# A macaron block on one core: attention's step in a new order, and the stages on both sides of it overlapped

## The diff under test

In attention's step, ScalarE norms the next batch first and the expert rows only after the first exponential, and copies the output before the turned rows. TensorE turns and multiplies attention's output in bank `gb` ahead of the value projections. VectorE adds the result right after the choice, then assigns places, and takes the far maximum last; the gates, the far reciprocal, the tags and all scatters of a batch move into the next step. In front of attention the empty step -2 goes, and batch 1 is gathered after the first roots. Behind it step B + 1 goes: the last batch is routed on all engines within tiles 1 to 5 of the second feed-forward, its rows are scattered in tiles 8 to 14, the first 21 tiles take rows of 14 batches only, and results have four buffers in place of two. Helpers that are only split or get another bank are left out here.

```diff
--- before.py
+++ after.py
@@ -41,9 +41,13 @@
-    PHASES = (tuple(W[0] * TOPK * (g + 1) // SH - E + 1 for g in range(UNITS[0] - 1)) + (TILES,), (W[1] * TOPK * (UNITS[1] - 1) // SH - E + 1, TILES))
+    PHASES = (tuple(W[0] * TOPK * (g + 1) // SH - E + 1 for g in range(UNITS[0] - 1)) + (TILES,), (W[1] * TOPK * (UNITS[1] - 2) // SH - E + 1, TILES))
...
-    PAD_AT, TABLE_AT, REACHED_AT = (2, 4), ({0: 2, 4: 3}, {1: 1}), 32
+    PLACED_BY = (UNITS[1] - 2, UNITS[1])
+    TURN_AT, RATE_AT, PLACE_AT = 2, 3, 4
+    ROWS_AT = {1: (2, 0), 2: (2, 1), 4: (2, 2), 5: (2, 3), 8: (1, 0), 10: (1, 1), 12: (1, 2), 14: (1, 3)}
+    PAD_AT, TABLE_AT, REACHED_AT = (2, 8), ({0: 2, 4: 3}, {6: 1}), 32
+    YB = 4
@@ -314,7 +318,7 @@
             def some(i):
...
-            for i in range(-2, B + 2):
+            for i in range(-1, B + 1):
...
         def par(i, odd):
@@ -410,7 +418,7 @@
                         else:
-                            n = UNITS[1] - len(PHASES[1]) + p + 1
+                            n = PLACED_BY[p]
@@ -554,12 +562,18 @@
+                if i == -1:
+                    for k in range(TOPK):
+                        gather(1, k)
                 if 0 <= i - 3:
-                    scatter(1, i - 3, 1 - par(i, odd), LATE, 4)
+                    scatter(1, i - 3, 1 - par(i, odd), 0, LATE)
...
+                if 0 <= i - 3:
+                    scatter(1, i - 3, 1 - par(i, odd), LATE, 4)
+                if finish:
...
-                if route:
-                    scatter(1, i - 2, par(i, odd), 0, LATE)
             def merge(b, u):
@@ -706,7 +718,10 @@
             def tile_step(t, u, left):
-                scatter_results(t, u)
+                scatter_results(t, t % YB)
+                if t in ROWS_AT:
+                    back, n = ROWS_AT[t]
+                    scatter(1, B - back, (B - back) % 2, n, n + 1)
...
-            scatter(1, B - 1, (B - 1) % 2, LATE, 4)
+            roots(B + 1, False, True)
@@ -743,18 +758,25 @@
             def attention_step(i, odd, fetch, project, middle, finish, route):
...
+                if 0 <= i - 3:
+                    tag_rows(i - 3, 1 - par(i, odd))
                 if finish:
+                    act.wait_ge(g_chain, i)
+                    nc.scalar.activation(g_prob[:, :], g_exp[:, :], ACT.Identity, scale=g_rec[:, 0:1]
+                                         ).then_inc(p0_done, 1)
+                if project or route:
+                    act.wait_ge(rstd_done, i + 2)
+                if project:
+                    norm_attention(b)
+                if finish:
+                    act.wait_ge(o_full, i)
+                    nc.scalar.copy(o_sb[:, :], ob[:, 0:MT_AT + NM]).then_inc(ob_done, 1)
...
-                if project or route:
-                    norms(i, par(i, odd), project, route)
...
-                if finish:
-                    act.wait_ge(o_full, i)
-                    nc.scalar.copy(o_sb[:, :], ob[:, 0:MT_AT + NM]).then_inc(ob_done, 1)
...
+                if route:
+                    norm_experts(i - 2, par(i, odd))
@@ -772,47 +796,44 @@
-                    twin(i - 2, par(i, odd))
...
+                if finish:
+                    turned_output(i)
+                if project:
...
+                if route:
+                    route_e(1, i - 2, par(i, odd))
+                    twin(i - 2, par(i, odd))
...
-                if route:
-                    route_e(1, i - 2, par(i, odd))
-                    tag_rows(i - 2, par(i, odd))
-                if middle:
-                    act.wait_ge(g_chain, i + 1)
-                    nc.scalar.activation(g_prob[:, :], g_exp[:, :], ACT.Identity, scale=g_rec[:, 0:1]
-                                         ).then_inc(p0_done, 1)
-                if finish and not project:
-                    turned_output(i)
             def weights(i, h):
...
@@ -827,15 +848,13 @@
-                if finish:
-                    turned_output(b - 1)
             def turned_output(i):
...
-                nc.scalar.copy(atT[:, 1:S], pj[0][:, 1:S])
-                nc.scalar.copy(atT[:, 0:1], pj[0][:, S:S + 1]).then_inc(atT_done, 1)
+                nc.scalar.copy(atT[:, 1:S], gb[:, 1:S])
+                nc.scalar.copy(atT[:, 0:1], gb[:, S:S + 1]).then_inc(atT_done, 1)
@@ -869,6 +888,20 @@
+            def last_batch(t, u):
...
+                m, at = B - 1, (B - 1) % 2
+                if t == TURN_AT - 1:
+                    act.wait_ge(rstd_done, m + 4)
+                    norm_experts(m, at)
+                elif t == TURN_AT:
+                    route_x(1, m, at, spare(u))
+                    twin(m, at)
+                elif t == PLACE_AT:
+                    route_e(1, m, at)
+                elif t == PLACE_AT + 1:
+                    tag_rows(m, at)
             def relu(ffn, t, u):
...
+                    if ffn == 1:
+                        last_batch(t, u)
...
+                if ffn == 1:
+                    tag_rows(B - 2, B % 2)
@@ -1072,12 +1109,16 @@
-                if i == B + 1:
+                if 0 <= i - 3:
+                    gates(1, i - 3, 1 - par(i, odd))
+                if finish:
+                    dve.wait_ge(gexp_done, i)
+                    nc.vector.reciprocal(g_rec[:, :], g_sum[:, :]).then_inc(g_chain, 1)
+                if i == B:
...
-                if middle:
...
+                if finish:
+                    dve.wait_ge(wo_full, i)
+                    xr = xres[:, bass.ds((i - 1) * NT_B, NT_B), :]
+                    nc.vector.tensor_tensor(xr, xr, gb[:, 0:S].rearrange("p (t d) -> p t d", t=NT_B),
+                                            ALU.add).then_inc(res_done, 1)
+                if route:
+                    assign(1, i - 2, par(i, odd), ob[:, PX_AT:PX_AT + (W[1] + 1) * E])
...
-                if route:
-                    assign(1, i - 2, par(i, odd), ob[:, PX_AT:PX_AT + (W[1] + 1) * E])
-                    gates(1, i - 2, par(i, odd))
-                if middle:
-                    dve.wait_ge(gexp_done, i + 1)
-                    nc.vector.reciprocal(g_rec[:, :], g_sum[:, :]).then_inc(g_chain, 1)
-                if finish:
-                    dve.wait_ge(wo_full, i)
-                    xr = xres[:, bass.ds((i - 1) * NT_B, NT_B), :]
-                    nc.vector.tensor_tensor(xr, xr, pj[1][:, 0:S].rearrange("p (t d) -> p t d", t=NT_B),
-                                            ALU.add).then_inc(res_done, 1)
             def choose(ffn, m, u, logits):
@@ -1318,17 +1355,19 @@
             def result(ffn, t, u):
...
-                wait_some(dve, stored[u] if ffn else rows_stored[u], (t - u) * (16 if ffn else 8))
                 if ffn == 0:
+                    wait_some(dve, rows_stored[u], (t - u) * 8)
...
+                a = t % YB
+                wait_some(dve, stored[a], (t // YB) * 32)
...
@@ -1338,7 +1377,15 @@
+                    if ffn == 1 and t == RATE_AT:
+                        choose(1, B - 1, (B - 1) % 2, spare(u)[:, 0:W[1] * E])
+                    if ffn == 1 and t == PLACE_AT:
+                        assign(1, B - 1, (B - 1) % 2, spare(u)[:, 0:(W[1] + 1) * E])
...
+                    if ffn == 1 and t == PLACE_AT:
+                        gates(1, B - 1, (B - 1) % 2)
+                        count_tiles(1, 1)
+                        end_of_rows(1)
...
+                if ffn == 1:
+                    norms(B + 1, (B + 1) % 2, False, True)
+                    gates(1, B - 2, B % 2)
@@ -1471,15 +1517,17 @@
+                    turn_far(i - 1)
...
-                    if not (isinstance(b, int) and b < 3):
-                        pe.wait_ge(atT_done, b - 2)
...
+                if finish:
+                    far_values(i - 1, 1 - par(i, odd))
+                if project:
...
-                if project:
-                    project_slots(b, range(7, 9), middle, route)
...
-                    if project:
-                        pe.wait_ge(vb_done, b + 1)
-                    elif not (isinstance(i, int) and i < 2):
-                        pe.wait_ge(atT_done, i - 1)
                     for t in range(NT_B):
-                        nc.tensor.transpose(pj[0][:, t * P:(t + 1) * P], att[:, t, :], ident[:, :])
-                    nc.tensor.matmul(pj[0][:, S:S + 1], g_out[:, :], ones[0:NH, :], start=True, stop=True
+                        nc.tensor.transpose(gb[:, t * P:(t + 1) * P], att[:, t, :], ident[:, :])
+                    nc.tensor.matmul(gb[:, S:S + 1], g_out[:, :], ones[0:NH, :], start=True, stop=True
...
+                if project:
+                    project_slots(b, range(7, 8), middle, route)
+                if finish:
+                    pe.wait_ge(atT_done, i)
+                    for t in range(NT_B):
+                        last = nc.tensor.matmul(gb[:, t * D:(t + 1) * D], atT[:, t * P:(t + 1) * P], woT[:, :],
+                                                start=True, stop=True)
+                    last.then_inc(wo_full, 1)
+                if project:
```

(118 more changed lines are left out.)

1 line of the change is left out of this document (removed).

## The program it belongs to

```python
x = x + 0.5 * ffn(layernorm(x))
x = x + attn(layernorm(x))
x = x + 0.5 * ffn(layernorm(x))

def attn(x):
    q, k, v = (split_heads(x @ W.T) for W in (Wq, Wk, Wv))
    s = where(abs(i - j) <= 16 or i == 0 or j == 0, q @ k.T * 8 ** -0.5, -inf)
    return merge_heads(softmax(s) @ v) @ Wo.T

def ffn(x):                              # dense in the reference
    logits = x @ Wr + br
    gate = softmax(where(in_top_2(logits), logits, -inf))
    y = einsum('teh,ehd->ted', relu(einsum('td,edh->teh', x, W1) + b1), W2) + b2
    return einsum('ted,te->td', y, gate)
```

## Baseline

| | |
|---|---|
| median of 3 runs | 738.23 us (734.72 to 740.07) |
| the profiled execution | 732.91 us, span 731.2 us |
| busy, of the span | PE 77%, DVE 74%, POOL 55%, ACT 45% |
| chain that ended last | PE 46%, DVE 24%, ACT 9%, POOL 8%, issue 6%, DMA 4% |
| 290 to 560 us (attention) | PE 209.96, DVE 216.68, ACT 143.24, POOL 169.72 us busy of 270; granted TensorE clock 0.94 |
| 560 to 575 us (start of the second tiles) | PE 9.90, DVE 8.08 us busy of 15; granted TensorE clock 0.59 |
| 575 to 590 us (the tiles running) | PE 13.82, DVE 12.23 us busy of 15; granted TensorE clock 1.00 |

### Its profile

How to read it: one execution, slowest core, us unless ns; L and a number is a source line. 1 busy time by engine, 2 the same in 40 slices (tenths; PEclk the granted TensorE clock), 3 DMA queues, 4 the chain that set the end, 5 groups by cost and what they waited for, 6 DMA issues and landing times.

```text
span 731.2 us, 25603 instructions
## 1 busy us (share of the span) xinstructions
PE 562.3 (77%) x9812; PEld 464.0 (63%) x9828; DVE 539.0 (74%) x1576; ACT 329.5 (45%) x821; POOL 402.0 (55%) x667
## 2 busy tenths in 40 slices
PE   2567999999827788878787878888762999999900
PEld 2435789999715666666666666666651798888800
DVE  6899777777518768888888887888846777777734
ACT  1233445555315555555566555555531455555400
POOL 3477778800063546776666666665544466565610
PEclk9865899999958999999999999999965899999965
DMA  7521463333210001100101000110000343333256
GB/s 226 163 61 58 122 177 103 89 88 88 61 36 17 13 13 33 32 29 28 32 27 29 28 26 26 32 32 19 14 20 24 106 122 89 89 87 79 66 169 191
DMA packets 65946, 50.12 MB, mean 69 GB/s; under 512 B 7996, under 2 KB 59452, under 8 KB 65830
## 3 DMA queue, kind: packets, MB, share of 16 engines
q1 hardware_dynamic: 57190, 30.70, 15.3%
q0 software_dynamic: 8640, 17.78, 7.6%
HBM read 25.28 MB, written 23.15 MB: 66 GB/s over the span
## 4 chain that ended last, share of the span: by engine, by line
PE 46%; DVE 24%; ACT 9%; POOL 8%; issue 6%; DMA 4%; SPq 2%; POOLq 0%; DVEq 0%; ACTq 0%
PE psum L1668 5%; PE psum L1690 5%; DVE w1f L1036 5%; PE psum L1670 5%; PE psum L1669 4%; PE psum L1691 4%; PE psum L1689 4%; PE psum L1579 3%; PE psum L1605 3%; ACT vbd L822 2%; PE psum L1657 2%; ACT w1f L799 2%; DMA xn<-result_rows 2%; POOL v_root L618 2%; PE psum L1544 1%
## 5 line engine op out<-in xcount | busy, mean ns | idle before, releaser
L1314 DVE SCALAR_TENSOR_TENSOR rl<-psum,rh 128x512 f16<-128x512 f32 x156 | 104.5, 689 | 39.5 <-ACT rh L877 38.9
L1691 PE MATMUL psum<-w2h,rl 128*128 x624 | 115.6, 219 | 0.0
L1690 PE MATMUL psum<-w2l,rh 128*128 x624 | 115.5, 219 | 0.0
L1689 PE MATMUL psum<-w2h,rh 128*128 x624 | 112.9, 219 | 0.0
L877 ACT ACTIVATE rh<-psum 128x512 f16<-128x512 f32 x156 | 93.2, 597 | 40.5 <-PE psum L1670 36.1
L705 POOL DMA_INDIRECT result_rows<-ysb,y_row x78 | 74.7, 958 | 52.5 <-DVE ysb L1331 39.4
L1668 PE MATMUL psum<-gh,w1h 128*128 128x256 f16 x312 | 87.3, 280 | 4.7 <-DVE gl L1309 4.0
L647 POOL DMA_INDIRECT dispatch_rows<-xn,slot_i x64 | 64.1, 1001 | 42.7 <-ACT xn L863 30.2
L1669 PE MATMUL psum<-gl,w1h 128*128 128x256 f16 x312 | 86.8, 278 | 0.0
L1670 PE MATMUL psum<-gh,w1l 128*128 128x256 f16 x312 | 86.6, 278 | 0.0
L658 POOL DMA_INDIRECT xn<-expert_rows,y_at_i x64 | 62.4, 975 | 32.0 <-DMA expert_rows<-ysb 17.0
(11 more groups left out here) (271 smaller groups left out, 1400.8 us busy)
## 6 DMA issues: line engine op xcount, KB each, us to landing
xg<-dispatch_rows SPq DMA_DIRECT2D x39, 130.0 KB
xg<-first_rows SPq DMA_DIRECT2D x39, 128.0 KB
expert_rows<-ysb SPq DMA_DIRECT2D x39, 128.0 KB, 2.0
xn<-result_rows SPq DMA_DIRECT2D x32, 128.0 KB, 2.8
xres<-in_L_attn_x_dram SPq DMA_DIRECT2D x4, 512.0 KB, 6.1
w1f<-in_L_ffn_W_dram SPq DMA_DIRECT2D x1, 2048.0 KB, 9.3
out_dram<-xres SPq DMA_DIRECT2D x4, 512.0 KB, 3.5
result_rows<-ysb,y_row POOLq DMA_INDIRECT x78
```

The costliest lines, as they stand in the source:

```text
L1314: nc.vector.scalar_tensor_tensor(out=rl[:, u, 2 * h:2 * h + 2, :].rearrange("p j s -> p (j s)"), in0=z[2 * u + h], scalar=0.0, in1=rh[:, u ...
L1689: nc.tensor.matmul(o, rh[:, u, j, a], wh, start=False, stop=False)
L1690: nc.tensor.matmul(o, rh[:, u, j, a], wl, start=False, stop=False)
L1691: last = nc.tensor.matmul(o, rl[:, u, j, a], wh, start=False, stop=(j == HC - 1))
```

## A guess before measuring

No engine is full in attention; two chains closing at almost the same moment bound a step of about 20.1 us, and TensorE's sets the new one. Sum: 738.2 - 15 - 11 + 3 - 0.5, about 715 us, range 703 to 727.

## Timing with the edit

Change in run time: -4.6%.

The changed kernel takes 703.62 us (median of 4 runs, 701.02 to 703.92) against 736.48 us of the kernel before in the same comparison (734.65 to 740.07): ratio 0.954, 95% interval 0.9492 to 0.9589. The profiled executions stand closer, 732.91 and 703.83 us, spans 731.2 and 702.1.

The account below looks back on a forecast made before the run.

Parts of the forecast that it names:

- two chains: Attention step: VectorE, GpSimd's roots and the norms; TensorE's scores and weighted values. Both must shrink, by 2.0 and about 1.0 us.
- TensorE's chain: Attention step, scores and weighted values: about 1.0 us shorter, sets the step, 15 us over 15 steps.
- The two terms: TensorE in attention's step: scores start some 0.6 us sooner; o_sb's copy (0.35 us) runs while TensorE turns the next rows.
- the one put at nothing: TensorE, from the mask to the turn of the next rows: the prediction's sum counts no saving there.
- The given-back part: Slower side: norm ahead of second exponential, result ahead of far scores each cost TensorE 1 us a step; tiles stall; about 742 us.
- Behind attention: Last result to first matmul, 12.8 us: only norms, gates, tags and a split stay, about 3 us; 10 us less.
- a clock that falls less: Behind attention: the clock should fall less, worth 1 us.
- The 3 us to be given back in the tiles: Feed-forward tiles: the last batch's choice, places and gates burden VectorE there, 3 us back.
- In front: Before attention: the second gathers hid behind the first's landing, 0.5 us less.
- The base: Time of the kernel before from which the prediction's sum starts: 738.2 us.

## Afterwards

### Why the prediction was right or wrong

The time was forecast as 715 us, from 703 to 727, and faster with a chance of 0.89. It came out at 703.62 us, at the very bottom of that range: about 33 us less than the kernel before instead of 23. The direction held, and so did the picture of two chains that close a step together. The step that failed is the size of TensorE's chain: 1.0 us less per step was forecast, and it became 1.8 us in an ordinary step. Nor did the prediction name the wait that the runs show as the main cause.

**The main cause.** Two thirds of the gain are the order of attention's step, one third the overlap on both sides of it: with that overlap taken back the kernel took 716.24 us, ratio 0.969, against 0.954 for the whole change. So the order is worth about 22.7 us, the overlap about 11.2; the forecast had 15 and 8.5. In the step the main cause is that attention's output no longer waits for ScalarE's copies of the values. Before, TensorE turned the output in the PSUM bank that these copies were still reading, and waited for them 13.4 us in 11 steps. With the output put back behind these copies on TensorE and ScalarE, and nothing else undone, the changed kernel took 725.97 us, about 20 us of its gain lost (ratio 0.981 instead of 0.954). The other way round, the kernel before with its output turned and copied ahead of the values in a bank that is free by then, and nothing else changed, went to 727.11 us, ratio 0.988, 9 us less. The Trainium skill, "Perfetto Trace Analysis", section "Matmul Optimizations", advises to use all 8 PSUM banks so that more instructions can run in parallel. The 9 us agree with it, but another bank alone was not enough: with the output put back it was turned in the free bank too, and TensorE waited 13.4 us in 11 steps all the same, as ScalarE copied the turned output only after the values.

**The step's two chains (right in kind, TensorE's mis-sized).** The prediction saw two chains that close together, over VectorE and the norms (2.0 us shorter by its count) and over TensorE (about 1.0 us shorter: the scores start 0.6 us sooner, and a copy of the output of 0.35 us leaves the path), and let the second set 15 steps: 15 us. Measured in the traces: 18.5 us, 299.1 to 280.6 us over 15 steps; by the timed runs about 22.7 us. An ordinary step went from 20.09 to 18.27 us, 1.8 us. The two terms themselves came out: in the median of 11 steps the first matmul that adds the mask starts 0.59 us sooner (11.47 to 10.88 us after the copy that opens the step). The far scores, those of the global token's query, start no sooner (10.03 and 10.12), since TensorE now waits there for VectorE's choice of experts, 9.9 us in 11 steps; but the multiplication by Wo, which stood between them and the mask, is done ahead of them. The term that failed is the one put at nothing: from the mask to the turn of the next rows the time was taken as unchanged, and its median went from 8.02 to 7.14 us. Of this, 0.57 us is the run of 128 score matmuls, 1.78 us before and 1.21 after: before, two of its matmuls start 0.2 to 0.3 us behind the one ahead of them, for which the trace names no releaser, and after none does. Which part of the order brings this stays open. The early output alone does not, as it left the run at 1.77 us (median of all 16); and with the output put back, or with ScalarE's old order (both norms first, the copy of the output behind that of the turned rows), the run still takes 1.21 us in many steps. The copy of the output beside TensorE and the later norm of the expert rows were real: with ScalarE's old order the changed kernel took 713.86 us, about 8 us more (ratio 0.965, 0.960 to 0.971, against 0.954, 0.949 to 0.959).

**The given-back part.** The prediction named a wait of the far scores for the result, and of TensorE for the later norm, as the way to a slower kernel, 1 us each in every step. Both waits are there, but small: 3.2 us for the result and 5.0 us for the norm from 300 to 520 us, 12 times each. The rest of the order gains little by itself: with the output put back and ScalarE's old order together the kernel took 735.43 us, ratio 0.994, although the overlap on both sides was still there. That is about 30 us lost, more than the 22.7 us of the whole order. A part of this may be the clock, which was 0.92 from 300 to 520 us in that run and 0.98 before the change. So nearly all of the order's gain hangs on the output coming early and on ScalarE's order.

**Behind attention (right in size).** Forecast were 10 us less up to the first matmul; measured 9.9 us (22.1 to 12.2). Another 1 us was expected from a clock that falls less; that missed: the first tile's matmuls still take 0.21 us instead of the later 0.11 in both traces, and the 13.3 us from the first matmul have a granted clock of 0.87, like 0.85 before. The 3 us to be given back in the tiles were 1.6 us from the first matmul to the end of the span. Not foreseen was where: TensorE stands 1.2 us for one tile's rows, which are loaded behind the pads (the pads' waiting ends with `pad_row` at 559.80, the rows' transfer takes 3.35 us).

**In front (a miss, small).** The prediction let the second gathers hide behind the landing of the first, 0.5 us. They did so only in part: the statistics were ready at 209.94 us and the roots began at 211.32, right after the eighth gather. The change gave about 1.3 us there; 0.9 us more in that stretch were there before the attention stage began.

**The base.** The sum started from 738.2 us, the comparison's median for the kernel before is 736.48 and its profiled execution 732.91. This scatter is 5 us, as large as most terms of the sum.

**Open.** Some steps of the changed kernel are over 20 us long. In the chain of one of them TensorE sits 1.45 us in "issue" inside its run of small matmuls, which names no releaser; no run took this apart. Nor was it tried which part of the order shortens the run of score matmuls, or what in the rest of the order costs time.

### What to carry to other kernels

When a wait is for an engine that only empties a PSUM bank, ask whether the next result can go into another bank, and whether that engine can copy it out before the others: here getting out of one such wait, of 1.2 us in a step of 20, was worth 9 us alone and 20 us within the new order, of a gain of 33. Where two chains close at the same moment, price both, and price the stretch that follows a removed wait as well, which need not keep its length. A reordering is a sum of parts with different signs; undo the parts singly and together before keeping all of them.

### What the runs showed of the hardware that was not expected

A wait can cost more than its length. With attention's output put back behind the values, TensorE waited 1.2 us in a step and then fell to 1.2 GHz (granted clock 0.50 from 405 to 407 us); in the chain of waits four of its next mask matmuls took 1.82 us, where three took 0.81 in the changed kernel. The Trainium skill, "Perfetto Trace Analysis", section "Matmul Optimizations", says that the matmul engine scales its power with utilization and that matmuls should therefore follow each other in batches; the trace of that run agrees. But the same wait in the kernel before, also 13.4 us in 11 steps, mostly left the clock at 2.4 GHz (0.98 from 300 to 520 us, against 0.94 with the output put back), so the wait alone does not tell whether the clock falls.
